# Decoder kernel, cross attention stage: scores formed two head pairs ahead in three buffers, the maxima turned in another place, batches written out

## What was changed

A step now forms the scores of pair q+2 while it attends to pair q; there are three score buffers, and to make room one small buffer of partial sums (two tiles wide) in place of two of four tiles, so GpSimd adds in 12 instructions a pair, not 6. The maximum of pair q+1, complete since the step before, is turned and reduced in the middle of the scores, and is spread before `attend`, which is no longer cut in two and waits for all four exponentials. VectorE's last shift stands before the last two running maxima, ScalarE's last exponential before the last copy. More of the fills stand between the score groups. All 128 pairs are written out, on every engine. Cut to its core:

```diff
-PARTS = 6
+PARTS = 12
-EARLY = {0: [("cp", 3)], 1: [("s", 0, 0), ("s", 0, 1)], ...
+FIRST = {0: [("cp", 3)], 1: [("s", 0, 0), ("s", 0, 1)], ...
+SECOND = {1: [("s", 0, 2), ("s", 0, 3)],
+          2: [("s", 1, 2), ("s", 1, 3)],
+          3: [("vc", 1)],
+          4: [("kt", 0)],
+          5: [("kt", 1)],
+          7: [("cp", 2)]}
 LATE = {0: [("out", 0), ("out", 1)],
-        1: [("s", 0, 2), ("s", 0, 3)],
-        2: [("s", 1, 2), ("s", 1, 3)],
-        3: [("vc", 1)],
-        4: [("kt", 0), ("tq", 0)],
-        5: [("kt", 1)],
+        4: [("tq", 0)],
+        5: [("tq", 2)],
         6: [("c", 0, 0), ("c", 1, 0), ("cp", 0), ("c", 0, 1), ("c", 1, 1), ("cp", 1)],
-        7: [("cp", 2), ("c", 0, 3), ("c", 1, 3), ("tq", 3)]}
+        7: [("c", 0, 3), ("c", 1, 3), ("tq", 3)]}
+PAIRS = B * HP
+LEAD = 2
+SCORE_BUFFERS = 3
-        sT = [c.sb(f"sT{i}", [P, 2, AT, S]) for i in range(2)]
+        sT = [c.sb(f"sT{i}", [P, 2, AT, S]) for i in range(SCORE_BUFFERS)]
-        part = [c.sb(f"part{i}", [P, 2, 4, S]) for i in range(2)]
+        part = c.sb("part", [P, 2, 2, S])
-        def cycles(eng, turn):
-            turn(0)
-            with eng.Fori(0, B - 2) as j:
-                turn(j + 1)
-            turn(B - 1)
...
             # TensorE
-            def step(b, p, lead, main):
+            def step(q):
+                b, p = divmod(q, HP)
+                lead, main = q + LEAD < PAIRS, q >= 0
                 if lead:
                     for g in range(3):
-                        scores(nb, np_, g)
-                if is_real(nq - 2):
-                    denominators(nq - 2, np_)
+                        scores(q + LEAD, g)
+                if q > 0:
+                    denominators(q - 1)
+                if -1 <= q < PAIRS - 1:
+                    make(b, ("mx", (p + 1) % HP))
+                if lead:
+                    scores(q + LEAD, 3)
                 if main:
-                    make(b, *EARLY.get(p, []))
+                    make(b, *FIRST.get(p, []))
                 if lead:
-                    for g in range(3, SGROUPS):
-                        scores(nb, np_, g)
+                    scores(q + LEAD, 4)
                 if main:
-                    attend(b, p, 0)
+                    make(b, *SECOND.get(p, []))
+                if lead:
+                    scores(q + LEAD, 5)
+                if -1 <= q < PAIRS - 1:
+                    spread_max(b, (p + 1) % HP, q + 1)
+                if main:
+                    attend(q)                    # waits for all four exponentials
                     make(b, *LATE.get(p, []))
-                if lead:
-                    make(b, ("mx", np_))
-                    spread_max(b, np_, nq)
-                if main:
-                    attend(b, p, 1)
...
             # ScalarE, step
                 ahead(0)
                 ahead(1)
                 weigh(0, 0)
                 ahead(2)
                 weigh(0, 1)
-                if is_real(q - 1):
+                if q > 0:
                     invert_denominators(q - 1)
-                if main:
-                    keep(b, *EARLY.get(p, []))
                 ahead(3)
                 weigh(1, 0)
+                fills(FIRST)
                 ahead(4)
+                weigh(1, 1)
+                fills(SECOND)
                 ahead(5)
-                weigh(1, 1)
...
             # VectorE, step
                 lower(0, 0)
+                ahead(1)
                 lower(0, 1)
-                ahead(1)
                 ahead(2)
+                if q > 0:
+                    normalise(q - 1)
+                if -1 <= q < PAIRS - 1:
+                    keep(b, ("mx", (p + 1) % HP))
                 lower(1, 0)
-                if is_real(q - 1):
-                    normalise(q - 1, (p - 1) % HP)
-                if main:
-                    keep(b, *EARLY.get(p, []))
                 ahead(3)
+                lower(1, 1)
+                if q >= 0:
+                    keep(b, *FIRST.get(p, []), *SECOND.get(p, []))
                 ahead(4)
                 ahead(5)
-                lower(1, 1)
-                if main:
+                if q >= 0:
                     between(b, p)
-                if lead:
-                    keep(b, ("mx", np_))
...
             # GpSimd, the sums of a pair
-            adds = [(sums, tiles[:, 0:4, :], tiles[:, 4:8, :])]
+            adds = [(sums, tiles[:, 0:2, :], tiles[:, 2:4, :])]
+            adds += [(sums, sums, tiles[:, kt:kt + 2, :]) for kt in (4, 6)]
...
             # each engine
-            cycles(eng, turn)
+            for q in range(-LEAD, PAIRS):
+                step(q)
```

More of the change, by code:

```diff
@@ L1894, in cycle @@
     def cycle(self, b):
-        if isinstance(b, int) and b < 1:
+        if b < 1:
             return ("before", 0) if b < 0 else ("first", 0)
-        if isinstance(b, int) and b >= B - 1:
+        if b >= B - 1:
             return ("last", B - 2) if b == B - 1 else ("after", B - 2)
@@ L2122, in turn, with next_values @@
[L2122 to L2138, removed]
+            def next_values(q):
+                if 0 < q + 1 < PAIRS:
+                    if q > 0:
+                        hold(sp, u_ps, q)
+                    load_values(*divmod(q + 1, HP))
@@ new lines, in next_keys @@
+            def next_keys(q):
+                if q + LEAD + 2 < PAIRS:
+                    hold(sp, s_ps, (q + LEAD + 1) * SGROUPS)
+                    load_keys(*divmod(q + LEAD + 2, HP))
+            def step(q):
+                b, p = divmod(q, HP)
+                more = b < B - 1
+                next_values(q)
+                next_keys(q)
+                if b < 0:
+                    return
+                if p == 0 and more:
+                    hold(sp, fill_ps, FILLS.done(b - 1, ("ti",)))
+                    load_ctx(b + 1)
+                if p == 1:
+                    skew_scores(b)
+                if p == 2 and b:
+                    store(b - 1)
+                if p == 2 and more:
+                    hold(sp, x_used, b + 1)
+                    load_x(b + 1)
+                if p == STEP_FAR:
+                    skew_probs(b)
@@ L2281, in make, with scores @@
                         makers[item[0]](b, item)
-            def scores(b, p, g):
-                q = b * HP + p
+            def scores(q, g):
+                b, p = divmod(q, HP)
                 if g == 0:
-                    pe.wait_ge(k_in[p % 2], 16 * (b * (HP // 2) + (p // 2 + 1)))
+                    pe.wait_ge(k_in[p % 2], 16 * (q // 2 + 1))
                     wait_kept(pe, b - 1, ("tq", p // 2))
@@ L2311, in spread_max, with attend @@
                 mm.then_inc(spread, 1)
[L2313 to L2321, removed]
+            def attend(q):
+                p = q % HP
+                pe.wait_ge(v_in[p % 2], 16 * (q // 2 + 1))
+                wait_past(pe, normed, q)
+                pe.wait_ge(exps, 4 * (q + 1))
+                for kt in range(AT):
                     m = P if kt < AT - 1 else LAST
@@ L2324, in attend @@
                         rows = slice(CD * o, CD * o + CD)
-                        mm = nc.tensor.matmul(ps_u[rows, 0, :], v[p % 2][0:m, kt, rows], sT[p % 2][0:m, o, kt, :],
+                        mm = nc.tensor.matmul(ps_u[rows, 0, :], v[p % 2][0:m, kt, rows], sT[q % SCORE_BUFFERS][0:m, o, kt, :],
                                               start=(kt == 0), stop=(kt == AT - 1), skip_group_check=True)
-                if piece == 1:
-                    mm.then_inc(u_ps, 1)
-            def denominators(q, p):
+                mm.then_inc(u_ps, 1)
@@ L2332, in denominators @@
+            def denominators(q):
                 pe.wait_ge(parted, PARTS * (q + 1))
-                for i in range(4):
+                for i in range(2):
                     for o in range(2):
                         rows = slice(CD * o, CD * o + CD)
-                        mm = nc.tensor.matmul(ps_u[rows, 1, :], ones[:, 0:CD], part[p % 2][:, o, i, :],
-                                              start=(i == 0), stop=(i == 3), skip_group_check=True)
+                        mm = nc.tensor.matmul(ps_u[rows, 1, :], ones[:, 0:CD], part[:, o, i, :],
+                                              start=(i == 0), stop=(i == 1), skip_group_check=True)
@@ L2338, in denominators, with step @@
                 mm.then_inc(den_ps, 1)
-            def step(b, p, lead, main):
-                nb, np_ = (b, p + 1) if p + 1 < HP else (b + 1, 0)
-                nq = nb * HP + np_
+            def step(q):
+                b, p = divmod(q, HP)
+                lead, main = q + LEAD < PAIRS, q >= 0
                 if lead:
                     for g in range(3):
-                        scores(nb, np_, g)
-                if is_real(nq - 2):
-                    denominators(nq - 2, np_)
+                        scores(q + LEAD, g)
[5 more added lines that the diff above has]
+                    scores(q + LEAD, 3)
@@ L2371, in _ @@
+                if main:
```

(163 more changed lines are left out.)

29 lines of the change are left out of this document (6 added, 23 removed).

## What the kernel has to compute

```python
# H = 16 heads, D = 64, SCALE = D ** -0.5, x: (16, 256, 128), context: (16, 1601, 128)
q = _heads(x @ Wq)
...                                    # text stream: keys, values and relative positions
def stream(W_k, W_v, ctx):
    kh = _heads(ctx @ W_k)
    vh = _heads(ctx @ W_v)
    a = jax.nn.softmax(jnp.einsum('bihd,bjhd->bhij', q, kh) * SCALE, axis=-1)
    return jnp.einsum('bhij,bjhd->bihd', a, vh)
out = out + stream(Wk_ip, Wv_ip, ctx_i) * (jnp.tanh(alpha) + 1.0)
out = out + stream(Wk_ap, Wv_ap, ctx_a) * (jnp.tanh(beta) + 1.0)
return out.reshape(b, nq, INNER) @ Wo + bo
```

## Where the time went without the edit

| what | value |
|---|---|
| three timed runs | 7024.42, 7016.92, 7018.62 us; median 7018.62 |
| the profiled execution | 7025.77 us, span 7024.1 us |
| score matmuls (L2298) of the stage | from 2803.2 to 6294.2 us |
| PE, DVE, ACT, POOL busy from 4000 to 4200 us | 146.62, 124.69, 100.48, 87.12 us of 200 |
| granted TensorE clock from 4000 to 4200 us | 0.89 of full speed |
| small steps of a pair, mean of one: maximum of the two halves (L2616), reduction of the turned maximum (L2384), logarithm and exponential that invert the denominators (L2462, L2464), normalisation (L2630) | 691, 688, 393 and 417, 425 ns |
| one pair on PE, from the timeline: a score group of 8 matmuls; the sixth group after the first of its step (steps from 4097.60 and from 4128.12 us) | 1.14 us; starts 10.66 and 11.64 us later |

### One profiled run, no edit

One profiled execution on the slowest core, in us unless ns is written; L12 is line 12 of the kernel. 1 busy time (PEld: TensorE's weight loads), 2 busy tenths in 40 slices (PEclk: granted clock), 3 DMA queues, 4 the chain that ended last, 5 costly groups with the idle time before them and its releaser, 6 DMA issues. The chain is left out here.

```text
span 7024.1 us, 95938 instructions
## 1 busy us (share of the span) xinstructions
PE 5407.3 (77%) x32146; PEld 3586.8 (51%) x32146; DVE 4255.5 (61%) x5018; ACT 3282.4 (47%) x5361; POOL 2086.5 (30%) x1063
## 2 busy tenths in 40 slices
PE   6777799967899936777777777777777777775898
PEld 3443588856544415444444444444444444443676
DVE  7889544443798971666666666666666666664112
ACT  4555454411466622554455445554554455551334
POOL 4344100000000750443444344433444344442000
PEclk8888899978899968888888888888988888886999
DMA  0000000021388824222222222222222222220000
GB/s 15 8 9 8 17 11 9 9 60 50 126 309 316 310 90 146 83 74 75 62 77 70 78 61 78 79 70 75 64 79 73 76 68 67 79 77 19 12 9 15
DMA packets 399360, 529.22 MB, mean 75 GB/s; under 512 B 156042, under 2 KB 260962, under 8 KB 396770
## 3 DMA queue, kind: packets, MB, share of 16 engines
q1 hardware_dynamic: 399073, 524.98, 22.6%
HBM read 272.85 MB, written 252.05 MB: 75 GB/s over the span
## 5 line engine op out<-in xcount | busy, mean ns | idle before, releaser
L2449 ACT ACTIVATE cross_sT<-cross_ps_s 128x1024 f32<-128x1024 f32 x768 | 775.5, 1025 | 1091.8 <-PE cross_ps_s L2298 1091.4
L2298 PE MATMUL cross_ps_s<-cross_qT,cross_kT 64*128 64x256 f32 x6144 | 903.2, 427 | 495.3 <-DVE cross_run L2613 381.0
L2298 PEld LDWEIGHTS cross_ps_s<-cross_qT,cross_kT 64*128 64x128 f32 x6144 | 596.3, 203 | 773.7 <-DVE cross_run L2613 418.2
L2549 POOL TENSOR_TENSOR cross_part<-cross_sT 128x1024 f32<-128x1024 f32 x256 | 605.3, 2364 | 1262.2 <-ACT cross_sT L2457 1151.6
L2625 DVE TENSOR_TENSOR cross_sT<-cross_sT,cross_ps_m 128x2048 f32<-128x2048 f32 (+1 forms) x512 | 884.9, 1749 | 138.2 <-PE cross_ps_m L2309 138.2
L2457 ACT ACTIVATE cross_sT<-cross_sT 128x2048 f32<-128x2048 f32 (+1 forms) x512 | 761.8, 1488 | 415.2 <-DVE cross_sT L2625 415.2
L2613 DVE TENSOR_TENSOR cross_run<-cross_run,cross_ps_s 128x1024 f32<-128x1024 f32 x512 | 625.2, 1221 | 520.0 <-ACT cross_sT L2449 519.8
L2325 PE MATMUL cross_ps_u<-cross_sT,cross_v 128*64 128x256 f32 (+1 forms) x6144 | 931.1, 465 | 3.1 <-DVE cross_oT L2630 3.1
L2549 POOL TENSOR_TENSOR cross_part<-cross_part,cross_sT 128x768 f32<-128x768 f32 (+1 forms) x512 | 643.4, 1278 | 730.5 <-ACT cross_sT L2457 727.8
L2325 PEld LDWEIGHTS cross_ps_u<-cross_sT,cross_v 128*64 128x64 f32 (+1 forms) x6144 | 513.3, 169 | 386.7 <-issue 264.3
L1597 PE MATMUL dkv_bank<-dkv_ctxT,dkv_wk 128*128 128x512 f32 x768 | 336.8, 598 | 142.2 <-ACT dkv_kst L1643 118.6
(11 more groups left out here) (364 smaller groups left out, 9819.1 us busy)
## 6 DMA issues: line engine op xcount, KB each, us to landing
keys_dram<-dkv_kst SPq DMA_DIRECT2D x384, 256.0 KB, 2.0
values_dram<-dkv_vst SPq DMA_DIRECT2D x96, 1024.0 KB, 4.1
cross_kT<-keys_dram SPq DMA_DIRECT2D x128, 768.0 KB, 4.2
cross_v<-values_dram SPq DMA_DIRECT2D x128, 768.0 KB, 4.2
skew_rel_dram<-cross_skew SPq DMA_DIRECT2D x16, 1632.0 KB, 9.9
cross_skew<-skew_rel_dram SPq DMA_DIRECT2D x16, 616.0 KB, 4.6
skew_prob_dram<-cross_pcat SPq DMA_DIRECT2D x16, 616.0 KB, 7.8
ffn_w<-in_ffn_w_dram SPq DMA_DIRECT2D x32, 256.0 KB, 2.7
```

Of the source, the lines that this page charges most:

```text
L2298: mm = nc.tensor.matmul(ps_s[g % 2][:, o, i, :], kT[p % 2][rows, kt * P:(kt + 1) * P], qT[rows, p, :], start=True, stop=True)
L2449: nc.scalar.activation(sT[p % 2][:, :, SG_T * g:SG_T * g + SG_T, :], ps_s[g % 2][:, :, :, :], ACT.Copy)\
L2549: nc.gpsimd.tensor_tensor(dst, left, right, ALU.add).then_inc(parted, 1)
```

## Measured

The kernel now needs 5.8% less time.

The kernel after takes 6614.72 us (median; 6613.26 to 6614.88) against 7017.77 us for the kernel before on the same chip: ratio 0.9423, 95% interval 0.9407 to 0.944.

The account below looks back on a forecast made before the run. No engine was held full: TensorE, ScalarE and VectorE bind each other through two score banks and the chain maximum, shift, exponential, attention. Reordering 50 us plus loop 81 us gave 6890 us, range 6740 to 7010.

Parts of the forecast that it names:

- The loop costs 81 us: TensorE's uncaused idle before score matmuls, 13 times about 6.2 us in the 14-turn loop, was all taken as gained: 81 us.
- The chain to the start of attention, from first scores to last exponential, takes 17.0 us: In one step after the change, listed operations 15.1 us, with handoffs about 16.5, plus 0.5 for ScalarE's fills, before attention.
- the 16.5 us that it gave to a step without fills: Scores, copies, maxima, shifts, exponentials and exchange up to attention: 15.1 us, with a dozen handoffs about 16.5 us.
- the 0.5 us for fills: ScalarE's fills were said to add 0.5 us to the chain ahead of attention.
- The reordering brings 0.4 us a pair: The new order of a step was to take 26.3 us a pair against 26.7 without the loop gap: 50 us.
- 26.7 us before and 26.3 us after: Predicted time of one pair: 26.7 us in the old order without the loop gap, 26.3 us in the new.
- the term of 7.3 us for attention: Attention's matmuls in the new step, taken as 931.1 / 128 = 7.3 us, wholly behind the chain to its start.
- The late fills were put at 2 us: Fills behind attention at the end of the new step were reckoned at about 2 us a pair.
- TensorE's wait for the reduced maximum, 2.4 us a pair, goes: TensorE's idle time until the reduced maximum is there, 305.3 us, was to go, the maximum being ready long before.
- The waits for the running maximum largely stay: TensorE's waits for the running maximum, 374.6 us, were to largely stay because the two score banks stay.
- GpSimd's added instructions hide: GpSimd's added instructions were to fit in its idle time.
- The forecast danger, attention wholly behind all four exponentials: If attention there cost 1 us a pair more and straight code were fetched no better: about 7060 us; slower 0.12.

## Looking back

### Why the prediction was wrong

**The main cause of the 403 us.** The exchange of the maximum (TensorE turns it, VectorE reduces it, TensorE spreads it) no longer stands at the end of a step, where everything waited for it, but among the score groups, where TensorE waits for ScalarE and VectorE anyway. With those three put back behind the attention, and scores one pair ahead, the kernel took 6817.3 us against 6614.7 us: 203 us, half of the gain. With them put back and scores still two pairs ahead it took 6886.3 us. The 69 us between these two lie in two steps of every batch, which begin late behind a maximum on VectorE that ran beside a long GpSimd instruction and took 4.5 us or more in place of 0.68 us. So the second pair of lead gave nothing but the room for the move. Of the rest, 94 us are the loop written out (that alone took the kernel before from 7021.4 to 6927.1 us), and the 110 us between 6927.1 and 6817.3 us are the other parts together: the new order on VectorE and ScalarE, attention in one piece, the second set of fills among the scores, three score buffers, smaller partial sums.

**"The loop costs 81 us": right.** It measured 94 us.

**"The chain to the start of attention, from first scores to last exponential, takes 17.0 us": right in its sum, wrong in its end, and partly by luck.** Measured 17.05 us on average. But the 16.5 us that it gave to a step without fills measured 15.8 us, and the 0.5 us for fills over 1.2 us, which cancelled. And attention did not wait for the last exponential in 112 of 128 steps: over the third to the fourteenth batch it started 1.5 us after that exponential on average, when TensorE was done with the sixth score group, the fills ahead of it and the spread.

**"The reordering brings 0.4 us a pair": wrong; it brought 2.5** (27.24 us a step with only the loop written out, 24.75 after). The step that failed is the difference of two step lengths, 26.7 us before and 26.3 us after, and most of all the term of 7.3 us for attention in the second. The miss of 2.1 us has three terms:

- Attention was put at 7.3 us, the mean of the kernel before. Its matmuls took 5.96 us in the kernel after. The 7.3 us held much time at half the clock, and that isn't a property of the matmuls but of what stands ahead of them. In the kernel after the granted clock was 1.00 before a wait of 3.5 us and 0.50 after it; in the kernel before it was 0.50 over the first 2.7 us of an attention behind a wait of 2.2 us and one score group. The quickest step of all shows what attention takes without slow matmuls: 5.62 us in the old order, in two pieces, and 5.40 us in the new one. So of the 7.25 us before about 1.6 were slow time, and of the 5.96 us after about 0.6. Before, attention was cut in two, with a wait for the reduced maximum between the parts. After, it stands in one piece behind the sixth score group and the spread, which take a part of the slow time in its place (the score matmuls took 957.9 us against 903.2). This is 1.3 us of the 2.1. It is not without a price there: attention starts behind these two, and with repeated score groups in the waits of the kernel after it started 0.29 us earlier. Nor does all of a shorter attention reach the end: in the old order with the loop written out, repeats of a score group that kept TensorE busy cut attention from 7.48 to 6.38 us and let it start 0.47 us earlier, 201 us in all, and the time fell by 71 us, with the wait for the reduced maximum rising from 290.6 to 321.8 us. The Trainium skill, page "TensorE: Matmul & The Clock Gate", section "HAM oscillation — how this bites in real kernels", describes a kernel whose bursts of matmuls each follow a wait and each begin at the slow clock. By that rule the mean of the old order could not be carried over; the rows of this trace, 0.50 behind the wait of 3.5 us, agree.
- The step before was put at 26.7 us without the loop gap, and it is 27.24 us. The stage was read as ending at 6294 us, the edge of a stretch that had been asked for; its score matmuls run to 6345.7 us. This is 0.4 of the 0.5 us missing; the batches counted here, the third to the fourteenth, have the rest.
- The late fills were put at 2 us, and 1.74 us stand behind the attention: 0.3 us.

**"TensorE's wait for the reduced maximum, 2.4 us a pair, goes": right in effect, wrong as told.** Over the whole stage it was 316 us and is 306 us. It moved from the spread, which everything awaited, to fills among the score groups. What left the path is the exchange with its handoffs: behind the start of attention there are 1.74 us besides attention, against 3.98 us with the exchange at the end.

**"The waits for the running maximum largely stay": wrong.** They fell from 381 to 186 us, as TensorE now spends that time in the wait for the reduced maximum. With the exchange back at the end they were 304 us, and fills among the score groups waited another 204 us for ScalarE and VectorE. So idle time was there in either case, and the exchange uses it.

**"GpSimd's added instructions hide": the rows agree.** GpSimd was busy 2513 us after and 2087 us before, and TensorE's denominators (135.5 us from 2780 to 5910 us) had no idle time before them. That was not tried by itself.

**The forecast danger, attention wholly behind all four exponentials:** the later start is real, 13.08 to 17.05 us, 4.0 us a pair, and less than what it bought: 1.5 us of attention and 4.9 us behind its start.

**What stays open:** the 110 us of the other parts were split no further than the second set of fills, which is worth 59 us in the order after. A part of the 110 us shows as TensorE's wait for the reduced maximum, which fell from 290.6 us with the loop alone written out to 134.6 us with the exchange still at the end; which of the parts did that is not shown. How much the three buffers, the one-piece attention and the new order on VectorE and ScalarE bring one by one was not tried.

### What to carry to other kernels

When one engine waits in one part of every step, look there for room: put the round trips between engines that end the step (turn, reduce, spread) into that part, and lengthen the lead only if it permits that; a second pair of lead without moving the exchange did not help here (6886 us against 6817 us with one pair). Don't carry a mean matmul time from one order to another where the clock goes up and down: read it apart at full and at half clock, and ask what will stand behind the wait in the new order. Follow a chain on every engine: here TensorE's own matmuls ended it, and not the exponential they were reckoned to wait for. And check that a total comes from the whole stage, not from the stretch asked for.

### What the runs showed of the hardware

- More work made the kernel faster: with repeated score groups in its waits TensorE ran 33682 matmuls in place of 31122, the mean granted clock rose from 0.883 to 0.919 of full speed, and the time fell from 6614.7 to 6546.6 us.
- A turn of a loop whose body is one batch cost TensorE a gap of 6.2 us, 13 times, and written out the same code had none.
- A maximum of VectorE with both inputs in SBUF, 0.68 us as a rule, took 4.62 us while GpSimd multiplied in SBUF for 4.34 us, in the kernel with the exchange at the end and two pairs of lead. The Trainium skill, page "SBUF — State Buffer", section "Who interferes with whom", says that a VectorE instruction with two SBUF inputs contends with a GpSimd instruction that reads SBUF, and that the later one waits for the whole of the earlier; this row, whose maximum ended 0.6 us after the multiplication, agrees.
